# Layer 2 as one loop of 64 state steps over all four batches, both channel halves per instruction

### What is the reference?

```python
# state-space block, for one batch; 256 channels e, 16 states n, 512 times t
x_main, z = split(x @ W_in.T)
x_main = silu(conv3(x_main) + conv_b)          # depthwise, three taps
dbc = x_main @ W_x.T                           # dt_raw (64), Bm (16), Cm (16)
dt = softplus(dt_raw @ W_dt.T + b_dt)
h[t] = exp(dt[t] * A[:, n]) * h[t-1] + dt[t] * Bm[t, n] * x_main[t]   # one scan per n
y[t] = sum over n of h[t] * Cm[t, n]
y = ((y + x_main * D_param) * silu(z)) @ W_out.T
s = layernorm(y + x) * gamma + beta
# experts: all eight are computed for every token, two of them have a weight
w = softmax of the two largest of silu(x @ rw1 + rb1) @ rw2 + rb2
g = x + sum over e of w[e] * (silu(x @ we1[e] + be1[e]) @ we2[e] + be2[e])
X = X + s * silu(g)
```

### Which lines change?

The four calls become one, without a barrier in between. A state step `k` runs from 0 to 63 over batch and state. Each step has one B product, one scan, one C product and one addition to y, each 128x1024 over both halves; the first decay of the second half is held at zero, so that one scan serves both. `H` has four buffers in place of two. DVE does scan(k), outs(k-1), inputs(k+2), and then work of other parts at fixed steps. The high and the low part of B and C are stacked on 96 partitions and summed by one matmul with a selector that has two ones. The convolution goes from DVE to PE: three matmuls per half with projection weights scaled per tap. The front part of the next batch, and the tail of the last one, are spread over the steps of the running batch; PE's products for them go through one spare PSUM bank. Normalising goes from DVE to ACT. The experts' hidden values have three PSUM banks in place of four, one buffer `HH` of four tiles in place of two of them, and their second product is done chunk by chunk.

```diff
--- before.py
+++ after.py
@@ -1582,313 +1582,570 @@
-        def layer2(b):
+        def layer2():
...
+            NK = B * NS
...
+            front_order = {4: (("xnt",),), 5: (("r1",),), 6: (("logits",),), 7: (("c", 0), ("c", 1)), 8: (("dbc",),),
+                           9: (("dt", 0), ("dt", 1)), 14: (("wT",),)}
+            for n in range(NS):
+                for key in front_order.get(n, ()):
+                    use(key[0], 0, *key[1:])
+            spare_at = {}
+            for k in range(NK):
+                b, n = divmod(k, NS)
+                keys = []
+                if n == 1:
+                    keys.append(("bias", b))
+                if n == 3 and b:
+                    keys.append(("wo", b - 1))
+                if b + 1 < B:
+                    keys += [(key[0], b + 1, *key[1:]) for key in front_order.get(n, ())]
+                if n in (12, 13):
+                    keys.append(("z", b, n - 12))
+                for key in keys:
+                    use(*key)
+                spare_at[k] = keys
+            use("wo", B - 1)
...
+                DT = sbr("DT", [P, 2, 2, S], c=c)
+                DA = sbr("DA", [P, 4, 2, S], c=c)
+                H = sbr("H", [P, 4, 2, S], c=c)
+                YY = sbr("YY", [P, 2, S], c=c)
                 BCR = sbr("BCR", [96, 2, S], F32R, c=c)
...
+                HH = sbr("HH", [P, 4, S], c=c)
+                XT = sbr("XT2", [P, 2, S + 2], c=c)
...
+                        def add_y(k):
+                            b, n = divmod(k, NS)
+                            if n == 0:
+                                g.wait_ge(m0, read("c", b, 1))
+                                if b:
+                                    g.wait_ge(yz, b)
+                            if n == 0:
+                                plink(nc.gpsimd.tensor_tensor(YY[:, :, :], XM[:, :, :], Dp[:, :].unsqueeze(2).to_broadcast([P, 2, S]),
+                                                              ALU.mult))
+                            else:
+                                g.wait_ge(ya, k)
+                            g.wait_ge(hc, k + 1)
+                            nc.gpsimd.tensor_tensor(YY[:, :, :], YY[:, :, :], H[:, k % 4, :, :], ALU.add).then_inc(ya, 1)
...
+                        for k in range(1, NK):
+                            b, n = divmod(k, NS)
+                            add_y(k - 1)
+                            if n == 2 and b + 1 < B:
+                                scales(b + 1)
+                            if n == 4 and b:
+                                out_scales(b - 1)
+                        add_y(LAST)
...
+                            elif kind == "c":
+                                m = key[2]
+                                if b == 0 and m == 0:
+                                    pe.wait_ge(wj, 2)
+                                    pe.wait_ge(zd, 1)
+                                for j in range(3):
+                                    last = mm(o, WJ[:, m, j, :], XT[:, b % 2, j:j + S], start=j == 0, stop=j == 2)
...
+                        def b_row(k):
+                            b, n = divmod(k, NS)
+                            if n == 0:
+                                pe.wait_ge(bcr, b + 1)
+                            if k:
+                                pe.wait_ge(bm, k)
+                            else:
+                                pe.wait_ge(sl, 1)
+                                pe.wait_ge(zd, 2)
+                            mm(PS[:, 1, :], SEL[:, n:n + 1].to_broadcast([96, P]), BCR[:, b % 2, :]).then_inc(bp, 1)
+
+                        def c_row(k):
+                            b, n = divmod(k, NS)
+                            if k:
+                                pe.wait_ge(hc, k)
+                            mm(PS[:, 2, :], SEL[:, NS + n:NS + n + 1].to_broadcast([96, P]), BCR[:, b % 2, :]).then_inc(cp, 1)
...
-                        def rows(n, k, done):
-                            i = 64 + NS * k + n
-                            for part in range(2):
-                                last = mm(PS[:, k, :], identR[0:96, i:i + 1].to_broadcast([96, P]), BCR[:, part, :],
-                                          start=part == 0, stop=part == 1)
-                            last.then_inc(done, 1)
...
+                        for k in range(NK):
+                            for i in range(2):
+                                chunk(2 * k + i)
+                            if k:
+                                c_row(k)
+                            for key in spare_at[k][:1]:
+                                spare(key)
+                            for i in range(2):
+                                if 2 * k + 4 + i < 4 * NE * B:
+                                    hidden(2 * k + 4 + i)
+                            for key in spare_at[k][1:]:
+                                spare(key)
+                            if k + 3 < NK:
+                                b_row(k + 3)
+                        spare(("wo", B - 1))
...
+                        def decays(k):
+                            b, n = divmod(k, NS)
+                            if n == 0:
+                                act.wait_ge(dts, b + 1)
+                            if k == 0:
+                                act.wait_ge(wj, 2)
+                                act.wait_ge(zd, 3)
+                            if k >= 4:
+                                act.wait_ge(scn, k - 3)
+                            for m in range(2):
+                                nc.scalar.activation(DA[:, k % 4, m, m:], DT[:, b % 2, m, m:], ACT.Exp,
+                                                     scale=Aneg[:, m, n:n + 1]).then_inc(ex, 1)
...
+                        for k in range(NK):
+                            b, n = divmod(k, NS)
+                            more = b + 1 < B
+                            if n % 2 == 0 and k + 2 < NK:
+                                decays(k + 2)
+                                decays(k + 3)
+                            if n == 7 and more:
+                                x_silu(b + 1, 0)
+                            if n == 9 and more:
+                                dt_parts(b + 1, 0)
+                            if n == 13:
+                                z_silu(b, 0)
+                            if n % 2 and k + 1 < NK:
+                                for i in range(4):
+                                    hidden(2 * k + 2 + i)
...
+                        def correction(b):
+                            v.wait_ge(dte, b + 1)
+                            t = DTX[:, b % 2, :, :]
+                            link(nc.vector.tensor_scalar(t, E, 1.0, -1.0, ALU.add, ALU.add))
+                            nc.vector.tensor_tensor(t, E, t, ALU.subtract).then_inc(cor, 1)
+
+                        def dt_sums(b):
+                            d = DT[:, b % 2, :, :]
+                            v.wait_ge(cor, b + 1)
+                            v.wait_ge(m0, read("dt", b, 1))
+                            link(nc.vector.tensor_tensor(d, d, DTX[:, b % 2, :, :], ALU.add))
+                            v.wait_ge(dtl, b + 1)
+                            nc.vector.tensor_tensor(d, d, E, ALU.add).then_inc(dts, 1)
+
+                        def dt_x(b):
+                            v.wait_ge(dts, b + 1)
+                            v.wait_ge(m0, read("c", b, 1))
+                            nc.vector.tensor_tensor(DTX[:, b % 2, :, :], DT[:, b % 2, :, :], XM[:, :, :], ALU.mult).then_inc(dtx, 1)
...
+                        def inputs(k):
+                            b, n = divmod(k, NS)
+                            v.wait_ge(bp, k + 1)
+                            v.wait_ge(dtx, b + 1)
+                            if k >= 4:
+                                v.wait_ge(ya, k - 3)
+                            nc.vector.tensor_tensor(H[:, k % 4, :, :], DTX[:, b % 2, :, :],
+                                                    PS[:, 1, :].unsqueeze(1).to_broadcast([P, 2, S]), ALU.mult).then_inc(bm, 1)
+
+                        def scan(k):
+                            h = H[:, k % 4, :, :].rearrange("p m s -> p (m s)")
+                            v.wait_ge(bm, k + 1)
+                            v.wait_ge(ex, 2 * k + 2)
+                            nc.vector.tensor_tensor_scan(h, DA[:, k % 4, :, :].rearrange("p m s -> p (m s)"), h, 0.0,
+                                                         ALU.mult, ALU.add).then_inc(scn, 1)
+
+                        def outs(k):
+                            v.wait_ge(cp, k + 1)
+                            v.wait_ge(scn, k + 1)
+                            h = H[:, k % 4, :, :]
+                            nc.vector.tensor_tensor(h, h, PS[:, 2, :].unsqueeze(1).to_broadcast([P, 2, S]),
+                                                    ALU.mult).then_inc(hc, 1)
...
+                        def gated(b):
+                            v.wait_ge(m0, read("z", b, 1))
+                            v.wait_ge(ya, NS * (b + 1))
```

(221 more changed lines are left out.)

354 lines of the change are left out of this document (233 added, 121 removed).

### Where does the old version spend its time?

The page is one execution under the profiler, slowest core; times in us unless marked ns, Lnnn a source line. Parts: engine busy times, 40 slices in busy tenths (PEclk is TensorE's granted clock), DMA queues, the critical chain, the costliest instruction groups (busy, mean ns, idle before and its releaser), DMA issues. The chain is left out here.

```text
span 1635.7 us, 21776 instructions
## 1 busy us (share of the span) xinstructions
PE 1261.6 (77%) x7188; PEld 859.3 (53%) x7188; DVE 1070.3 (65%) x2581; ACT 724.0 (44%) x1526; POOL 599.8 (37%) x597
## 2 busy tenths in 40 slices
PE   1799999998997764666768865976784885888985
PEld 0345564554554653544564652653553554666664
DVE  1266767678786353565556995995997798634444
ACT  0255545544544243333236745653671672343322
POOL 1243344443348533332201441442343244225551
PEclk9999999999999787777787997898797798799998
DMA  8200000000000122430000000000000000001113
GB/s 172 80 1 1 1 1 1 1 1 1 1 6 28 52 78 58 129 116 7 8 1 1 1 0 1 1 0 0 1 0 1 1 1 1 27 14 34 35 34 90
DMA packets 54315, 40.36 MB, mean 25 GB/s; under 512 B 13175, under 2 KB 46685, under 8 KB 54205
## 3 DMA queue, kind: packets, MB, share of 16 engines
q1 hardware_dynamic: 35516, 23.91, 5.0%
q0 software_dynamic: 4544, 9.32, 2.1%
q10 hardware_dynamic: 14146, 5.75, 1.7%
HBM read 25.92 MB, written 13.04 MB: 24 GB/s over the span
## 5 line engine op out<-in xcount | busy, mean ns | idle before, releaser
L762 POOL TENSOR_TENSOR PR<-PR,R 128x256 f32<-128x256 f32 (+3 forms) x128 | 160.9, 1258 | 270.8 <-DVE R L1216 266.0
L1637 POOL TENSOR_TENSOR SA<-SA,H 128x512 f32<-128x512 f32 x64 | 81.6, 1275 | 258.4 <-DVE H L1864 258.4
L1859 DVE TENSOR_TENSOR_SCAN H<-DAS,H 128x512 f32<-128x512 f32 x128 | 174.2, 1399 | 0.0
L415 PEld LDWEIGHTS banks<-we,HH 128*128 128x128 f32 x1024 | 147.3, 214 | 10.3
L415 PE MATMUL banks<-BCR,identR 96*128 96x512 f32 x256 | 110.9, 520 | 53.9 <-DVE H L1864 44.3
L1033 ACT ACTIVATE PR<-banks,NM 128x129 f32<-128x129 f32 (+3 forms) x256 | 132.5, 526 | 43.7 <-DVE NM L1193 42.8
L415 PE MATMUL banks<-we,HH 128*128 128x128 f32 x1024 | 146.4, 297 | 0.0
L415 PEld LDWEIGHTS banks<-PTS,V 128*64 128x64 f32 x1280 | 73.0, 144 | 99.1 <-issue 90.6
L415 PE MATMUL banks<-XNT,we 128*128 128x512 f32 x256 | 120.7, 594 | 0.0
L415 PE MATMUL banks<-PTS,V 128*64 128x128 f32 x1280 | 105.4, 296 | 16.3 <-DVE PTS L1201 9.4
L1201 DVE COPY PTS<-banks 128x128 f32<-128x128 f32 (+3 forms) x128 | 62.2, 486 | 80.9 <-PE banks L903 78.5
(11 more groups left out here) (516 smaller groups left out, 2665.3 us busy)
## 6 DMA issues: line engine op xcount, KB each, us to landing
xsort<-zrow SPq DMA_DIRECT2D x1, 3072.0 KB, 13.1
XS<-xsort SPq DMA_DIRECT2D x12, 256.0 KB, 2.9
ysort<-PTS SPq DMA_DIRECT2D x12, 256.0 KB, 2.2
pj_stage<-in_L_ffn_w_proj SPq DMA_DIRECT2D x1, 2048.0 KB, 9.9
we<-in_L_ffn_we SPq DMA_DIRECT2D x1, 2048.0 KB, 9.6
we<-yrows SPq DMA_DIRECT2D x8, 256.0 KB, 5.0
X<-in_L_attn_resid_pre ACTq DMA_DIRECT2D x4, 256.0 KB, 4.6
xrows<-XN SPq DMA_DIRECT2D x4, 256.0 KB, 2.3
```

The lines of the kernel that those rows point to most:

```text
L415: return nc.tensor.matmul(o, l, r, start=start, stop=stop)
L762: nc.gpsimd.tensor_tensor(p, p, R[:, n, :].unsqueeze(2).to_broadcast([P, 2, w]), ALU.mult).then_inc(pn, 1)
L1637: nc.gpsimd.tensor_tensor(Y[m], Y[m], H[:, n % 2, m, :], ALU.add).then_inc(ya, 1)
L1859: nc.vector.tensor_tensor_scan(H[:, n % 2, m, :], DA[:, n % 4, m, :], H[:, n % 2, m, :], 0.0, ALU.mult, ALU.add).then_inc(scn, 1)
```

### What were the times without the change?

| what | value |
|---|---|
| time, median of 3 (lowest to highest) | 1633.1 us (1632.31 to 1635.7) |
| profiled execution: its own time | 1637.49 us |
| span of its trace | 1635.7 us |
| granted TensorE clock over the span | 0.885 |
| PE busy | 1261.6 us (77%) |
| DVE busy | 1070.3 us (65%) |
| ACT busy | 724.0 us (44%) |
| POOL busy | 599.8 us (37%) |
| layer 2, about | 850 to 1390 us of the span |

### What happened to the run time?

Faster: a run takes 1.7% less time than it did.

The changed kernel takes 1605.8 us (median of 4 runs, 1604.0 to 1608.7) against 1633.8 us before (4 runs, 1632.3 to 1635.7): 28.0 us less, a ratio of 0.983 with a 95% interval of 0.9811 to 0.9848. The profiled execution took 1605.71 us, its span is 1603.9 us.

A forecast was written before the change was run, and what follows sets the result against it. DVE was taken to bound the state loop: 438 us of DVE, first front 30, last tail 14 and PE waits 15 made 497 us against 540, 43 less. Predicted 1590 us, range 1562 to 1616 us.

The forecast's parts named there:

- the 49 us of each batch outside it: Per batch in layer 2, about 49 us lie outside the state loop, some 20 of them with DVE idle.
- one wide instruction in place of two gives little: In the state steps, merging instructions by itself brings little; the waits for POOL take it back.
- Waits for POOL: Scans starting while POOL adds wait: about 1.2 us behind the B product alone, 0.2 with an expert's addition between; 45 us.
- two products and one scan in 64 steps, without waits: DVE in the state loop: products about 1.2 us each, scan about 2.3, making 4.7 us; 298 us for 64 steps.
- additions of the experts: DVE's additions of 32 experts: four instructions of 0.33 us each, with overlap about 1.1 us; 35 us in all.
- other work of DVE under the loop, without waits: Other DVE work per batch, taken as 20 us without convolution, normalising and copies, three times under the loop: 60 us.
- DVE busy in the loop: DVE's sum of products, scans, expert additions, other work and waits for POOL in the loop: 438 us.
- waits for PE: In steps that also carry convolution, dt or projection matmuls, 15 us of waits for PE.
- first front: The part ahead of the first batch's state steps, not hidden under a loop: 30 us.
- last tail: The part behind the last batch's state steps, not hidden under a loop: 14 us.
- the forecast 43 us: Gain in layer 2: together 497 us against 540 us now, 43 us less.
- The way to the other side: PE's queue meets spare-bank round trips, B and C rows come late every step; stage 562 us, kernel 1655; slower 0.05.

### Why was the prediction right in direction and range, and what it sized wrongly?

The main cause of the gain is that the fronts and tails of the batches (what stands ahead of and behind the 16 state steps) now run under the state loop of another batch. With every part of the change kept but layer 2 called once per batch, the kernel took 1688.9 us; with the overlap it takes 1605.8 us. That is 83 us for the overlap, and the other parts, called by batch, cost 54 us against the kernel before (1634.95 us beside it), which leaves the 28 us that were measured. The split depends on the order in which the two are counted: more than half of the 54 us is that front and tail became 8 us longer in each batch, and the changed kernel pays for that openly only once. The overlap without the other parts, and the other parts (convolution on PE, normalising on ACT, four `H` buffers, one matmul per row) one by one, were not tried.

**What bounds the loop.** The prediction read the state loop as bound by DVE and the room as the 49 us of each batch outside it. That was right. DVE is busy for 412.4 of the loop's 455 us, and with POOL's addition cut to 8 of 512 columns per half DVE's busy time in the loop fell by 43.0 us and the loop with it, by 39.8 us. The plain steps did not become shorter (5.77 us each instead of 5.52), so the 27.5 us that layer 2 gained, 538.6 to 511.1 us, come from outside them. The time forecast was 1590 us with a range of 1562 to 1616 us; 1605.8 us lies inside, in the slower half.

**Merging costs time.** The prediction said that one wide instruction in place of two gives little, as the longer wait for POOL takes it back. It is worse than that. With only the steps of the changed kernel split in halves again the kernel took 1598.8 us, 7 us less; with only merged steps put into the kernel before it took 1666.3 us, 31 us more. In the old order of operations merging costs most, since each of the three instructions waits for the one just before it.

**Waits for POOL.** The prediction took a long scan as one that waits until POOL's addition ends, and put 45 us on such waits, all at the scans. The mechanism and the size were right, the place only in part. With the addition cut to 8 columns per half all scans took 2.26 to 2.30 us, their group lost 30.1 us of 176.2 us, four other groups of DVE in the loop lost 12 us together, and the kernel took 1568.0 us, 37.8 us less. The Trainium skill, page "SBUF — State Buffer", section "Who interferes with whom", says that a DVE instruction with two SBUF inputs contends with a GpSimd instruction that reads SBUF, that the ports they share are an exclusive lock, and that the order of issue decides which of them is blocked. The trace agrees: the scan (both operands in SBUF) ran 3.59 us with 1.44 us of the addition left, and the C product (one operand in PSUM) kept 1.19 us. The scan waits for no semaphore of this addition, so engines here do not wait for each other through semaphores alone.

**The terms of the sum.** The times are us; "measured" is the changed kernel's layer 2, its loop from the first B product to the last C product.

| term | forecast | measured |
|---|---|---|
| two products and one scan in 64 steps, without waits | 298 | 300 |
| additions of the experts | 35 | 35 |
| other work of DVE under the loop, without waits | 60 | 54 |
| overlap of neighbouring DVE instructions | none | -19 |
| waits for POOL | 45 | 42 |
| DVE busy in the loop | 438 | 412 |
| waits for PE | 15 | 25 |
| waits for ACT | none | 15 |
| first front | 30 | 37.8 |
| last tail | 14 | 18.4 |
| layer 2 | 497 | 511 |

Smaller gaps make the remaining 3 us of the loop. The forecast's 4.7 us for 64 steps are 301 us and not 298, which changes little. The loop took 455 us against 453, and that is luck: two errors of some 26 us cancel. DVE was busy for 26 us less than forecast, mostly because neighbouring instructions overlap by about 0.1 us: the durations of all groups in the loop add up to 431.4 us, the busy time is 412.4 us. And it stood idle for 42.6 us where 15 us was forecast: 20.8 us at the B product for PE and 4.3 at other places, and 10.9 us for ACT's exponential of dt and 3.7 for ACT's normalised tile, a wait that the sum put at nothing.

What made the gain smaller than forecast is the first front, taken as 30 us, and the last tail, taken as 14 us, neither with a reason. They took 37.8 and 18.4 us (850.05 to 887.82, and 1342.8 to 1361.16). Both grew, where the sum let them shrink: before, the front took 33.7 us (853.18 to 886.84) and the last tail 15.2 us (1376.59 to 1391.81). Front and tail together are 12 us of the gap; with 2 us in the loop and 1.4 us because layer 2 before was 538.6 and not 540 us, that is the 15.5 us by which the gain of 27.5 us in layer 2 falls short of the forecast 43 us.

In the new front the router, the convolution and the dt products pass one after the other through one PSUM bank, which ACT or DVE must empty each time. From the transposed input in SBUF to the source of dt, B and C in SBUF it takes 17.8 us (855.63 to 873.39) instead of 14.0 us (857.62 to 871.61), which is 3.8 of the 4.1 us by which the front grew. The first half of the convolution is released only when DVE has read the router's logits, and PE was granted 0.50 of its clock (1.2 GHz) in it, as in the 7 us before 861 us, of which it was busy for 5.4; the second half, at 1.00 (2.4 GHz), takes half as long (start and duration in us):

```profile
861.36 5.49 PE L415 MATMUL banks<-XT,WJ 128*128 128x512 f32 x6 [0.28 <-DVE LG L1989]
...
867.88 2.74 PE L415 MATMUL banks<-XT,WJ 128*128 128x512 f32 x6
```

The kernel before had such a stretch too (eight records in 6.39 us at 0.57), so the clock alone does not explain the longer front. That the single bank does, and not the convolution's work on PE, is read from the trace and was not tried by itself. In the last tail DVE waits 2.2 us for POOL's last addition, 3.9 us for PE and 3.8 us for ACT's normalising, where its waits before were of 1.0 to 2.0 us each.

**Could PE's order have given it back?** This one order did not. With the B row issued ahead of the spare bank's products the kernel took 1602.6 us and layer 2 510.3 us, no clear difference: the wait at the B product fell by 2.5 us and the wait for the exponential rose by 4.0 us. PE is busy for 354 of 455 us in the loop at a granted clock of 0.91, which fits with a late product being pushed along the queue.

**The way to the other side**, that round trips through the spare bank hold up every step at 8.1 us, did not come: the 64 steps took 455 us, 7.1 us each with all the work of other parts in them, and 5.8 us where they had none.

### What carries over to other kernels?

When a serial part around a bound loop can be spread under the loop of the next batch, count that gain apart from everything that the rewrite changes besides: here it was worth 83 us, and the rest of the rewrite, called by batch, cost 54 us. Before merging two instructions of DVE into one wide one, look at what POOL does next to it: halves let POOL start after the first half and gave 7 us back. Price the first front and the last tail of a pipelined loop by themselves, since nothing hides them: here they grew by 4 and 3 us. When instructions of one engine are added up, take the distance from start to start and not the durations, which counted 19 us twice here.

### What did the runs show of the hardware that was not expected?

The exclusion between DVE and POOL goes both ways. In the changed kernel a POOL instruction on 4 columns that normally takes 0.23 us took 2.11 us when it started just after a scan. From the timeline:

```profile
907.61 2.26 DVE L2042 TENSOR_TENSOR_SCAN H<-DA,H 128x1024 f32<-128x1024 f32 x1
907.78 2.11 POOL L386 TENSOR_SCALAR rstd<-mv 128x4 f32<-128x4 f32 x1 [1.72 <-DVE mv L395]
...
950.78 2.36 POOL L1693 TENSOR_TENSOR YY<-YY,H 128x1024 f32<-128x1024 f32 x1 [5.92 <-DVE H L2049]
952.01 1.41 DVE L2006 CAST BCR<-XNT 32x512 fp32r<-32x512 f32 x1
```

It ended at 909.89 us, 0.02 us after the scan (909.87). Short and copying instructions of DVE were held up by POOL too: a product of 32 columns took 183 ns in the first front, where POOL adds nothing, and 1496 ns in the median of its four, and the cast of 32 partitions by 512 took 419 ns there and 1409 ns in the median. With POOL's addition cut to 8 columns per half they took 185 and 419 ns in the loop.
